# Weights of the first attention fetched by row halves, and its first norm by pairs of batches

**Trace summary.** How to read it: one execution, slowest core, us unless ns; L and a number is a source line. 1 busy time by engine, 2 the same in 40 slices (tenths; PEclk the granted TensorE clock), 3 DMA queues, 4 the chain that set the end, 5 groups by cost and what they waited for, 6 DMA issues and landing times.

```text
span 155.2 us, 4779 instructions; the slowest of 8 cores (154.2 to 155.2 us)
## 1 busy us (share of the span) xinstructions
PE 147.6 (95%) x1541; PEld 122.3 (79%) x1541; DVE 102.9 (66%) x307; ACT 83.7 (54%) x311; POOL 42.8 (28%) x61
## 2 busy tenths in 40 slices
PE   5999999999999999999999979999999999999992
PEld 1358799999999898978997545877665788999982
DVE  1576899766563459477065585796569787868672
ACT  3046459848927677564421358761769913185310
POOL 1200522555303434626303340311703541100000
PEclk9999999999999999999999999999999999999999
DMA  4999995000000000000007960000000000000001
GB/s 98 183 315 309 293 362 211 8 0 0 4 0 0 6 2 2 4 0 4 0 4 221 223 154 2 4 0 4 0 2 4 0 0 4 2 2 0 4 34 34
DMA packets 3815, 9.71 MB, mean 63 GB/s; under 512 B 720, under 2 KB 1360, under 8 KB 3536
## 3 DMA queue, kind: packets, MB, share of 16 engines
q1 hardware_dynamic: 3792, 9.41, 21.2%
HBM read 9.15 MB, written 0.26 MB: 61 GB/s over the span
## 4 chain that ended last, share of the span: by engine, by line
PE 80%; DVE 7%; DMA 5%; issue 4%; ACT 1%; SPq 1%; POOL 0%; DVEq 0%; ACTq 0%; POOLq 0%
PE bank L401 9%; PE bank L346 8%; PE bank L335 8%; PE bank L817 7%; PE bank L1418 7%; PE bank L429 6%; PE bank L415 5%; PE bank L444 5%; DMA wqk<-in_wqk 5%; PE bank L1487 4%; PE bank L929 3%; PE bank L949 2%; PE bank L1276 2%; PE bank L1265 2%; PE bank L1537 1%
## 5 line engine op out<-in xcount | busy, mean ns | idle before, releaser
L487 ACT ACTIVATE pc_exp<-bank,pc_neg_max 128x128 f32<-128x128 f32 x64 | 22.7, 374 | 6.8 <-DVE pc_neg_max L605 6.8
L649 POOL TENSOR_TENSOR pc_probs<-pc_exp,pc_exp_rsum 128x512 f32<-128x512 f32 x16 | 16.7, 1042 | 32.6 <-DVE pc_exp_rsum L612 28.5
L817 PE MATMUL bank<-zero 128*128 128x512 bf16 x74 | 20.3, 388 | 0.0
L401 PE MATMUL bank<-pc_kvT,pc_q 128*128 128x128 f32 x128 | 16.9, 276 | 0.2 <-issue 0.2
L522 DVE COPY pc_v<-bank 128x512 f32<-128x512 f32 x16 | 11.0, 687 | 9.1 <-PE bank L346 9.0
L401 PEld LDWEIGHTS bank<-pc_kvT,pc_q 128*128 128x128 f32 x128 | 15.9, 191 | 1.3 <-issue 0.9
L1182 ACT ACTIVATE at_exp<-bank,at_neg_max 128x64 f32<-128x64 f32 x48 | 13.0, 346 | 3.2 <-DVE at_neg_max L1194 3.2
L605 DVE TENSOR_REDUCE pc_neg_max<-bank 128x4 f32<-128x512 f32 x16 | 11.0, 687 | 4.7 <-PE bank L401 4.7
L487 ACT ACTIVATION_READ_ACCUMULATOR pc_exp<-bank,pc_neg_max 128x1 f32 x64 | 13.7, 214 | 0.0
L1428 ACT ACTIVATE mg_silu<-bank 128x256 f32<-128x256 f32 x18 | 6.5, 385 | 12.7 <-PE bank L1418 7.8
L817 PEld LDWEIGHTS bank<-zero 128*128 128x128 bf16 x74 | 7.1, 103 | 6.2 <-issue 1.7
(11 more groups left out here) (189 smaller groups left out, 366.0 us busy)
## 6 DMA issues: line engine op xcount, KB each, us to landing
w<-in_w SPq DMA_DIRECT2D x2, 1024.0 KB, 14.4
wqk<-in_wqk SPq DMA_DIRECT2D x4, 384.0 KB, 7.4
wg<-in_wg SPq DMA_DIRECT2D x1, 576.0 KB, 4.7
wu<-in_wu SPq DMA_DIRECT2D x1, 576.0 KB, 8.1
wd<-in_wd SPq DMA_DIRECT2D x1, 576.0 KB, 8.8
kv<-in_kv SPq DMA_DIRECT2D x2, 256.0 KB, 6.1
wv<-in_wv SPq DMA_DIRECT2D x1, 512.0 KB, 9.3
wout<-in_wout SPq DMA_DIRECT2D x1, 512.0 KB, 10.0
```

The costliest lines, as they stand in the source:

```text
L401: mm = pe.matmul(bank[c % 2][:, k * P:(k + 1) * P], self.q[:, b, h:h + 2, :], self.kvT[:, b, :], start=True, stop=True)
L487: e = act.activation(self.ex[i][:, k, :], bank[i][:, k * P:(k + 1) * P], ACT.Exp, bias=self.nmax[i][:, k:k + 1], scale=-1.0, accum_out=sel ...
L649: pool.tensor_tensor(self.pn[n % 2][:], self.ex[n % 2][:], self.rz[n % 2][:].unsqueeze(2).to_broadcast((P, 4, P)), ALU.mult).then_inc(self ...
L817: pe.matmul(self.bank[:], zero[:, 0:P], zero[:], start=True, stop=True)
```

**Timings so far.**

- time, median of 2 runs: 158.77 us (157.48 to 160.06)
- the profiled execution: 156.74 us, span 155.2 us
- spans of the 8 cores: 154.2 to 155.2 us
- TensorE busy: 147.6 us (95%)
- weight loads of TensorE: 122.3 us (79%)
- VectorE / ScalarE / GpSimd busy: 102.9 / 83.7 / 42.8 us
- chain that ended last: TensorE 80%, VectorE 7%, DMA 5%, issue 4%
- wqk, in the chain: 5%
- matmuls on zeros (L817): 20.3 us, 7% of the chain
- mean granted clock: 0.998 to 1.000 on each core

**Task.**

```python
x = layer_norm(x, ln_m_g, ln_m_b)            # the context
lat = layer_norm(latents, ln_l_g, ln_l_b)    # latents = _layernorm(x)
q = lat @ Wq
kv_input = jnp.concatenate([x, lat], axis=1)
k, v = jnp.split(kv_input @ Wkv, 2, axis=-1)
dots = jnp.einsum('bhid,bhjd->bhij', q, k) * scale
out = jnp.einsum('bhij,bhjd->bhid', softmax(dots), v)
return out.reshape(b, m, 1024) @ Wout
```

**Patch.** The loads of the query and key weights leave out the planes of zeros: each of the four rounds is fetched by two transfers, one for the lower 64 rows (planes 0 and 1 of its two pairs, two runs of 1 KB in each row, 128 KB) and one for the upper 64 rows, where planes 2 and 0 of neighbouring pairs lie side by side. The first of the upper ones takes seven planes in one run (3.5 KB a row, 224 KB), the next two take two runs of 1 KB (128 KB), and the last one four planes in one run (128 KB). A fold waits for both of its transfers. `cols` (the norm's gains and shifts and the identity, 73.5 KB) is issued ahead of them. The value weights come in two halves, the first of them between the second and the third round, the other behind the second half of `kv`. The norm works on pairs of batches, with a counter for each of its steps; statistics and application of a pair are steps of their own in the lists, and nothing else is moved there.

```diff
-    G.place("wv", [P, H0 * DH0])
+    G.place("wv", [P, H0 * DH0], pieces=2)
...
     def fold(self, pe, r):
-        G.wait(pe, "wqk", r)
+        pe.wait_ge(G.loaded["wqk"][r], 32)
...
     def transpose_kv(self, pe, half):
         for k in range(HB):
-            pe.wait_ge(self.s_ln, 12 * half + 9 + k)
+            pe.wait_ge(self.s_z, half * HB + k + 1)
...
     def scalar_start(self, act, k):
-            G.wait(act, "wv")
+            G.wait(act, "wv", k - 9)
...
     def vector_start(self, dve, k):
-        if k in (1, 2):
-            self.stats(dve, k - 1)
-        if k in (3, 4):
-            self.apply(dve, k - 3)
+        if k in (1, 2, 24, 25):
+            self.stats(dve, 2 * (k - 1) if k < 3 else 2 * (k - 24) + 1)
+        if k in (3, 4, 26, 27):
+            self.apply(dve, 2 * (k - 3) if k < 5 else 2 * (k - 26) + 1)
...
-    def stats(self, dve, half):
-        G = self.G
-        G.wait(dve, "kv", half)
-        for b in range(half * HB, (half + 1) * HB):
-            dve.bn_stats(self.st[:, b, :], G["kv"][:, b, :]).then_inc(self.s_ln, 1)
-        dve.wait_ge(self.s_ln, (4, 16)[half])
-        for b in range(half * HB, (half + 1) * HB):
-            dve.bn_aggr(self.mv[:, b, :], self.st[:, b, :]).then_inc(self.s_ln, 1)
+    def stats(self, dve, pair):
+        G, part = self.G, slice(2 * pair, 2 * pair + 2)
+        G.wait(dve, "kv", 2 * pair // HB)
+        for b in range(2 * pair, 2 * pair + 2):
+            dve.bn_stats(self.st[:, b, :], G["kv"][:, b, :]).then_inc(self.s_st, 1)
+        dve.wait_ge(self.s_st, 2 * pair + 2)
+        for b in range(2 * pair, 2 * pair + 2):
+            dve.bn_aggr(self.mv[:, b, :], self.st[:, b, :]).then_inc(self.s_mv, 1)
...
     def gpsimd_start(self, pool, k):
-        if k in (1, 2):
-            half = k - 1
-            part = slice(half * HB, (half + 1) * HB)
+        if 1 <= k < 5:
+            part = slice(2 * k - 2, 2 * k)
...
     "vector": (
-        "st:0:1 st:3 st:5:6 st:9 st:13 st:10 st:7:8 st:19:20 st:17:18 st:2 st:14 st:21 pc:0 st:22 pc:1 st:4 pc:7 "
+        "st:0 st:1 st:24 st:3 st:26 st:5 st:6 st:9 st:13 st:10 st:7 st:8 st:19 st:20 "
+        "st:17 st:18 st:2 st:25 st:14 st:21 pc:0 st:22 pc:1 st:4 st:27 pc:7 pc:12 st:11 "
...
     "gpsimd": (
-        "mx0:0 mx1:0 st:0:1 st:5 st:2 pc:7 pc:14 pc:21 pc:28 st:6 pc:35 pc:42 pc:49 pc:56 pc:63 pc:70 pc:77 "
+        "mx0:0 mx1:0 st:0 st:1 st:2 st:5 st:3 st:4 pc:7 pc:14 pc:21 pc:28 st:6 pc:35 "
...
+def load_query_keys(G, sp, r):
+    def planes(x, rows, first, count):
+        return x[rows].rearrange("p n t d -> p (n t d)")[:, first * D:(first + count) * D]
+
+    for x, count in (("lower", 6), ("upper", (7, 6, 6, 4)[r])):
+        rows = slice(0, DH0) if x == "lower" else slice(DH0, P)
+        first = 6 * r if x == "lower" or r == 0 else 6 * r + 2
+        dst, src = (planes(y, rows, first, count) for y in (G["wqk"], G.A["wqk"]))
+        if x == "lower" or 0 < r < FOLDS - 1:
+            dst, src = (y.rearrange("p (n d) -> p n d", d=3 * D)[:, :, 0:2 * D] for y in (dst, src))
+        sp.dma_start(dst, src).then_inc(G.loaded["wqk"][r], 16)
...
 def load_inputs(G, sp, pc):
     G.load(sp, "kv", 0, slice(0, HB))
+    G.load(sp, "cols")
     for r in range(FOLDS):
-        G.load(sp, "wqk", r, slice(2 * r, 2 * r + 2))
-        if r == 0:
-            G.load(sp, "cols")
-    G.load(sp, "wv")
+        load_query_keys(G, sp, r)
+        if r == 1:
+            G.load(sp, "wv", 0, slice(0, 512))
     G.load(sp, "kv", 1, slice(HB, NB))
+    G.load(sp, "wv", 1, slice(512, 1024))
     G.load(sp, "wout")
```

More of the change, by code:

```diff
@@ L217, in __init__ @@
         self.s_half, self.s_var = sem("s_half"), sem("s_var")
-        self.s_ln = sem("s_ln")
+        self.s_st, self.s_mv, self.s_z = sem("s_st"), sem("s_mv"), sem("s_z")
         self.s_rs, self.s_ve = sem("s_rs"), sem("s_ve")
@@ L560, in folded, with apply @@
         return self.G.bank[r % 4][:, 0:2 * D].rearrange("p (k d) -> p k d", k=2)
-    def stats(self, dve, half):
-        G = self.G
-        G.wait(dve, "kv", half)
-        for b in range(half * HB, (half + 1) * HB):
-            dve.bn_stats(self.st[:, b, :], G["kv"][:, b, :]).then_inc(self.s_ln, 1)
-        dve.wait_ge(self.s_ln, (4, 16)[half])
-        for b in range(half * HB, (half + 1) * HB):
-            dve.bn_aggr(self.mv[:, b, :], self.st[:, b, :]).then_inc(self.s_ln, 1)
-        part = slice(half * HB, (half + 1) * HB)
-        if half == 0:
+    def stats(self, dve, pair):
[6 more added lines that the diff above has]
+            dve.bn_aggr(self.mv[:, b, :], self.st[:, b, :]).then_inc(self.s_mv, 1)
+        if pair == 0:
             dve.wait_ge(self.s_var, 4)
-        dve.wait_ge(self.s_ln, (8, 20)[half])
+        dve.wait_ge(self.s_mv, 2 * pair + 2)
         dve.tensor_scalar(self.ve[:, part], self.mv[:, part, 1], self.var[:, 0:1], self.var[:, 1:2], ALU.mult,
                           ALU.add).then_inc(self.s_ve, 1)
-    def apply(self, dve, half):
+    def apply(self, dve, pair):
         kv = self.G["kv"]
-        dve.wait_ge(self.s_rs, half + 1)
-        for b in range(half * HB, (half + 1) * HB):
+        dve.wait_ge(self.s_rs, pair + 1)
+        for b in range(2 * pair, 2 * pair + 2):
             dve.tensor_scalar(kv[:, b, :], kv[:, b, :], self.mv[:, b, 0:1], self.rstd[:, b:b + 1], ALU.subtract,
-                              ALU.mult).then_inc(self.s_ln, 1)
+                              ALU.mult).then_inc(self.s_z, 1)
     def kv_copy(self, dve, half, kind):
@@ L628, in gpsimd_start @@
             pool.memset(G.ones[:], 1.0).then_inc(G.s_ones, 1)
-        if k in (1, 2):
-            half = k - 1
-            part = slice(half * HB, (half + 1) * HB)
-            if half == 0:
+        if 1 <= k < 5:
+            part = slice(2 * k - 2, 2 * k)
+            if k == 1:
                 pool.wait_ge(self.s_half, 1)
                 pool.wait_ge(G.s_ones, 1)
-            pool.wait_ge(self.s_ve, half + 1)
+            pool.wait_ge(self.s_ve, k)
             pool.tensor_tensor(self.rstd[:, part], self.ve[:, part], G.mhalf[:, part], ALU.pow).then_inc(self.s_rs, 1)
```

**After the run.** New time over old: 1.0131, so slower.

| | before | after |
|---|---|---|
| time, median | 158.26 us (42 runs) | 159.57 us (43 runs) |
| ratio to the kernel before | | 1.0131 (95% interval 1.0106 to 1.0157) |
| profiled execution | 156.74 us | 158.67 us |
| its span (slowest core) | 155.2 us | 156.8 us |
| spans of the 8 cores | 154.2 to 155.2 us | 155.8 to 156.8 us |

The kernel became slower by 1.3%, where a gain of 0.1 to 0.4 us was forecast. The medians stand over all runs and are 1.3 us apart, while the ratio leaves out the slowest runs but keeps 13 of the changed kernel in which a core ran at half clock for some us; where every core was at full clock the changed kernel took 158.99 us (23 runs), and the kernel before 157.60 and 157.29 us on two chips (15 and 11 runs), which is 0.9 to 1.1% apart.

What follows compares the result with a forecast made beforehand. TensorE's wait at the start for the second piece of query and key weights was taken as the bound. Gain 0.3 to 0.4 us, norm cost 0.2, stated sum 0.1 to 0.4 off 158.77; predicted 158.2 us, 156.4 to 159.5.

Steps and rivals of the forecast that it cites:

- The cost of the norm's steps ahead of the first value product: Second half, VectorE: one more short instruction and more dependent steps ahead of the keys' low part at 17.40, 0.2 us.
- All that is behind it runs by fixed lists and shifts along: Everything behind the low part of the keys in the second half: claimed only to shift in time, no size given.
- The third round of query and key weights: Kernel start: with the first value half ahead, 1449.5 KB against 1481.5, so its fold hardly comes earlier.
- The packets' cost: Start loads: packets of 1 KB in place of 3 KB, for which half of the 0.9 us gain was taken off.
- the second round's gain: Second piece of query and key weights, landing at 9.60: 937.5 KB ahead against 1097.5, 0.9 us at best.
- The first round: First piece of weights: 41.5 KB more ahead, +0.3 us from 7.0; its fold starts behind the warm matmuls at 7.43 anyway.
- The cap: Query products move from 11.63 to 10.92 at most, as the keys' low part hangs on folds' low parts in VectorE's list.
- The sum: Whole kernel: 0.3 to 0.4 us gained at the query products, 0.2 us lost to the norm, given as 0.1 to 0.4 off.

**Why the prediction was wrong.**

The forecast was 0.1 to 0.4 us faster; measured was slower, 159.57 us against 158.26 in the medians of all runs, a ratio of 1.0131 (1.0106 to 1.0157). The main cause is the norm by pairs of batches: with that part of the change alone the kernel took 159.00 us against 157.79, 1.2 us more, and with every core at full clock 158.98 against 157.60, where the whole change stands at 158.99. The changed loads alone gave 158.07 against 157.85. In the span of a single core the two add up: its median, at full clock, was 154.7 us before, 155.6 with either part alone, and 156.5 with both.

**The cost of the norm's steps ahead of the first value product was right in kind.** The prediction put 0.2 us on VectorE's longer chain there. It is 0.3: from the first query to the first value product each core of the two kernels takes 6.8 us with the norm by pairs and 6.5 without.

**"All that is behind it runs by fixed lists and shifts along" is the step that failed most.** At 61 us, in the first expert layer, VectorE writes two tiles (norm_z) while GpSimd multiplies the attention's probabilities. Before, VectorE's second tile started at 60.19 us and took 0.34, and GpSimd's product began at 60.59, when the tile was done. With the norm by pairs, GpSimd began at 61.50, 60 ns behind the start of the second tile, and that tile took 1.18 us, to 0.08 us behind GpSimd's end. This shows on all 8 cores of every profiled kernel with the new norm, and on none with the old norm, whatever the loads. With a wait that holds GpSimd until both tiles are written, they took 0.57 or 0.58 us again on each core, the median core span fell from 156.5 to 155.9, and the time with every core at full clock from 158.99 to 158.46. In the Trainium skill, "SBUF — State Buffer", section "SBUF: two separate sides", VectorE in some of its modes and GpSimd share a pair of ports as "an exclusive lock", held for a whole instruction. The trace agrees: whichever comes second ends or starts just behind the other, and removing the overlap removed the stretch. The same section of the Trainium skill gives the pair to whichever starts first; by the recorded starts VectorE's second tile was first, by 60 ns, and yet was the one held, so the recorded starts don't tell who has the ports. Nor did the change bring the two closer: what GpSimd's product waits for ends 0.09 us behind the start of the first tile in both kernels, and elsewhere the product starts 0.20 us later. In the kernel before it started 0.55 us later, so there GpSimd was held, by 0.34 us, and the output products still lay 17.93 us apart. What makes VectorE the one that is held, with the norm by pairs, is not shown; outside of the norm the order of an engine's instructions was the same in both kernels.

**A further 0.35 us lies outside of what the trace spans.** The time of a run less the span of its slowest core is 1.49 to 1.59 us in each kernel with the old norm and 1.84 to 1.96 in each with the new one. Neither the number of counters (one in place of three left it at 1.9; two unused ones in the old kernel left it at 1.5) nor the loads make it. Why the norm by pairs does stays open. So its 1.2 us are 0.3 in VectorE's chain, 0.6 in the clash with GpSimd, both as far as the span shows them (0.9), and 0.35 outside.

**The third round of query and key weights was mis-sized.** The prediction counted 1449.5 KB up to its end against 1481.5 and concluded that its fold hardly moves. It moved from a median of 10.9 to 11.7 us, and with it the first query product, from 11.63 to 12.62 on the slowest cores. The packets' cost had been taken off the second round's gain and not added to the third's. With whole rounds of 3 KB runs, in the same order, the third fold started at a median of 11.75 with 1737.5 KB ahead: up to there the row halves carried 1120 KB where whole rows carried 1408 (329.5 KB of kv and norm columns not counted), which gives an estimate of 0.8 of the rate, or 0.75 without the value half, which had whole rows in both. The Trainium skill, "SBUF — State Buffer", section "Door 1: The DMA port swizzle", gives 196 GB/s for partitions 0 to 63 and 328 for all 128, for transfers of 1 MiB, a ratio of 0.6; here the halves and their smaller runs together cost less than that, and the measurement decides. The remedy was the order: with the first value half moved behind the fourth round, no core waited for the third round, and the kernel was at 1.0032 of the one before (1.0003 to 1.0062), in place of 1.0131.

**The first round was taken to cost nothing, and it took up the second round's gain.** The prediction had the first round land 0.3 us later and its fold unmoved, behind the warm-up matmuls at 7.43. Its fold moved from a median of 7.1 to 7.7 us, and the second fold follows it by 1.88 us at the least. So the wait for the second round went away on most cores, as forecast, but its fold moved only from a median of 9.6 to 9.5 (from 9.73 to 9.42 on the slowest cores). The cap was right: the low part of the keys stayed tied to VectorE's list (10.49 before, 10.67 after) though the norm was done 0.5 us earlier.

**The sum didn't add up either.** A gain of 0.3 to 0.4 us less a cost of 0.2 is 0.1 to 0.2, not 0.1 to 0.4, and the 158.2 us that was forecast stands 0.57 below the 158.77 that it started from. Neither would have turned the forecast round.

**Why the loads alone cost so little in the kernel's time.** A core's span grows by 0.9 us, but the kernel ends with its slowest core, and with the old loads the cores lie further apart: where all were at full clock, the slowest stood 1.1 to 1.2 us above the median of its run in the kernel before, and 0.5 with the changed loads alone (medians over the runs). So the slowest went only from 155.8 or 156.1 us (two chips) to 156.2. With the value half behind as well it was 155.4, with a median core of 154.7, and the kernel without the norm's change was then 0.27% faster than before (0.9973, 0.9952 to 0.9994). Here the forecast gain was: in the leaner loads, if the value half doesn't stand in their way.

**What to carry to other kernels.**

Add up the bytes ahead of every piece that an engine waits for, not only ahead of the one that ends the wait today, and price each with its own packets; whatever is slipped in between moves the wait to the next piece. A split into smaller steps that shortens one chain by 0.5 us is worth nothing when another ends there, and the added steps lengthen every chain that they stand in, here by 0.3 us. Where VectorE and GpSimd work side by side, a small change can turn round which of them is held, tens of microseconds away and with no change in the lists: compare the durations of the same instruction in both traces before you believe that all behind a change only shifts.

**What the runs showed of the hardware.**

- A wait of TensorE at the start can cost more than its length. After 1.6 us without work, core 4 of the kernel with whole rounds ran at a granted clock of 0.50 for over 3 us; the spans of its cores at half clock were 158.4 to 159.9 us, against a median of 156.5 at full clock. In the kernels with the changed loads and the first value half behind the fourth round, 0 of 160 core spans had such a stretch; with the value half between, in the changed kernel 21 of 44 runs had a core with one, and in the kernel before, which waits there too, 4 of 19, 8 of 19 and 5 of 7 runs of three chips. The length of the wait doesn't settle it: with GpSimd held for norm_z, core 5 waited for 2.3 us ahead of its third fold (10.4 to 12.7) and kept a granted clock of 1.00, while cores 1, 4 and 6 of the same execution, after 1.9 to 2.1 us, went to 0.50.
- SyncE needed 0.60 to 0.69 us to issue a transfer of half the rows (128 KB and the one of 224), against 0.42 to 0.43 for one of all rows with 384 KB in the kernel before. With these and the value half ahead of it, the third round was issued at 5.28 and 5.92 us in place of 2.9.
- One instruction's duration can treble in the records with no sign of a wait: norm_z at 0.34 and 1.18 us. Its row has no idle time before it.
